# Gathered rows of a graph transformer kernel: stored as two f16 parts by the node stage, in place of being split after the transposes

## The chip, the cores and the metric

The kernel runs on one core of one Trainium2 chip. The metric is the device time of one execution in microseconds (us), median of the runs; the profile is of one further execution. Engines are named as in the profile: PE (TensorE matmul), PEld (its weight loads), DVE (VectorE), ACT (ScalarE), POOL (GpSimd), SP (SyncE, here an issuer of DMAs).

## The reference, cut to what matters

6250 nodes of 256 channels, 100000 edges. One layer is: layer norm; a graph part (messages summed over edges, then a node network of three matmuls with two layer norms of 1024 channels); a linear-attention part; their sum added to x; then a feed-forward part (FFN) that runs only on the rows that a router picks.

```
xn = _layernorm(x)
x = x + gnn(xn, edges) + mix(xn)
# the FFN part, on xn2 = _layernorm(x):
weights = xn2 @ wr + br
_, idx = top_k(weights, 3125);  sel_idx = idx[:3124]
sel = xn2[sel_idx]
h = gelu(sel @ w1 + b1);  y = (h @ w2 + b2) * weights[sel_idx]
x = x + (xn2 with y added at the rows sel_idx)
```

## The kernel before, in words

A program of one launch, with an instruction stream written by hand for each engine and semaphores between them; every engine runs its own stream in order. P is 128, C is 256 channels, H is 1024. It has these stages:

1. Edge stage (the first 1120 us of the span): gathers rows by indirect DMA, builds hidden rows, sums them by matmul with one-hot matrices into the SBUF array `acc` (four planes of 128 partitions by 6400 f32). The attention part runs between its steps.
2. Node stage (1120 to 2022 us): 49 tiles of 128 nodes in NN = 25 groups of two (the last has one). `turns` runs a software pipeline: in step g, layer 1 works on group g, layer 2 on group g-1, layer 3 on g-2 and the tail of the node network on r = g-3. Steps 0 to 2 and 24 to 27 are written out; steps 3 to 23 are a hardware loop of 21 turns, in which addresses and semaphore values come from registers.
3. Picking (2022 to 2086 us): a digit-by-digit search on DVE for the router's threshold, then the indices.
4. FFN stage (2086 us to the end): 25 tiles of picked rows in seven groups of four tiles (the last has one).

In the node stage DVE's order within a step is (`body_n` of the vector block): variance of layer 2 (L1586), `residual(g-3)`, `diagonal` (L1592) for layer 2, `normalise`, `scale` (L1600) and first `split` (L1607 cast, L1609 subtract) of layer 2's result, `join` (L1657), second `split`, variance of layer 1, `finish_rows(g-3)` (L1628, L1667 to L1678), then `diagonal` (L1592) for layer 1, on which PE's `spread` (L1196) waits, `scale` and `split` of layer 1's result. `finish_rows` computes the second layer norm's rows into `rows_u` (L1667), adds them to `xmix` (L1671, semaphore `base_out`), forms the router's dot products (L1675, one multiply-and-reduce for each tile), and copies them to `wr_all` (L1678). PE's order in a step puts `spread` for layer 1 between the third and fourth quarter of layer 2's matmuls (L1168).

POOL adds up squares for the variances (`total`, L670 and L673), takes powers (L662) and adds and multiplies rows (L683 to L696). ACT takes layer results out of PSUM (L874, L880) and applies affine and relu (L889).

SP stores for each group `rows_u` to `chosen_rows[.., 0, :]`, then `xmix` to `chosen_rows[.., 1, :]` and to the output (`store_rows`, L579 to L582), and loads the next group's `xmix` (L574) when these stores have landed. `residual` of the next group (L1638) waits for the same stores, since it overwrites `rows_u`.

In the FFN stage POOL gathers each tile's 2 x 256 f32 words (L709). For each group PE transposes the 256 channels of each tile by matmul with the f32 identity (L1257) into two PSUM banks `psX`, one bank for each half group of two tiles. ACT copies a bank to f16 as the high part (L925); DVE subtracts that from the bank and writes the rest as the low part (L1819, `low_rows`); PE then runs layer 1 of the FFN (L1268) with three products (high-high, high-low, low-high). ACT applies gelu (L934), DVE splits the result (L1840, L1842), PE runs layer 2 (L1281) of the group before, DVE finishes rows (L1852, L1856), POOL scatters them to the output (L715). `weights` (L1828, L1831) computes the picked rows' router weights on DVE.

```
    def turn_rows(g):
        pe.wait_ge(s.sel_in[g], 16 * (width(g) // P))
        ge(pe, s.sT_split, 2 * g)
...
    def ffn1(g):
        pe.wait_ge(s.sT_split, 2 * g + halves(g))
```

Of the kernel before, what the change touches and what calls it, by code (L numbers as in the profile page):

```python
# [23 lines left out]
P = 128  # L24
C = 256
# [88 lines left out]
def gps_kernel(nc, A, out, pl):  # L114
# [44 lines left out]
    with ctx:  # L159
# [106 lines left out]
        def sums(g):  # L266

            return acc[:, 0:CC, ds(g * NW, NW)]

        def hTs(g, part):  # L270

            return accw[:, CC + part:CC + part + 1, ds(g * 2 * NW, 2 * NW)].rearrange("p o (a b) -> p (o a) b", b=NW)
# [22 lines left out]
        sT = [late(2, CC, STG * P, dt=f16) for _ in range(2)]  # L295
        wraw, wsel, wdot, tilef = late(ST), late(ST), [late(C) for _ in range(STG)], late(ST)
        orow, yrow = [late(C) for _ in range(4)], [late(C) for _ in range(2)]
        gbig = Carver(big[:, 0:CC * H + HC * H])
# [19 lines left out]
        psF = [ps[:, b, :] for b in range(4)]  # L318
        psX = [ps[:, 4 + b, :] for b in range(2)]
        psP = [ps[:, 6 + b, 0:C] for b in range(2)]  # L320
# [13 lines left out]
          bit_step pick_step pool_spare dve_spare ws_in ws_stored ws_mid ws_hi ws_lo xmix_done  # L334
          idx_ready sT_ready sT_hi sT_split f1_ready gelu_done
          g_split y2_ready yrow_done orow_done wsel_done""".split()
# [102 lines left out]
        def _(sp):  # L439
# [136 lines left out]
            def store_rows(g):  # L576
                n = tiles_of(g)
                sp.wait_ge(s.xn2_done, g + 1)
                sp.dma_start(chosen_rows[:, ds(2 * g, n), 0, :], rows_u[:, 0:n, :]).then_inc(s.row_stored, 16)  # L579
                sp.wait_ge(s.base_out, g + 1)  # L580
                sp.dma_start(chosen_rows[:, ds(2 * g, n), 1, :], xmix[:, 0:n, :]).then_inc(s.row_stored, 16)
                sp.dma_start(out_rows[:, ds(2 * g, n), :], xmix[:, 0:n, :]).then_inc(s.row_stored, 16)  # L582
# [138 lines left out]
        def _(act):  # L721
# [197 lines left out]
            def take_rows(g):  # L919

                for h in range(halves(g)):
                    n = min(2, width(g) // P - 2 * h) * P
                    act.wait_ge(s.sT_ready, 2 * g + h + 1)
                    ge(act, s.f1_ready, HC * (g - 1))
                    a_.activation(sT[g % 2][:, 0, :, 2 * h * P:2 * h * P + n],  # L925
                                  psX[h].rearrange("p (a b) -> p a b", a=CC)[:, :, 0:n], ACT.Copy).then_inc(s.sT_hi, 1)

            def gelus(g):

                for j in range(HC):  # L930
# [4 lines left out]
                                  bias=fb1c[:, j:j + 1], scale=1 / WS).then_inc(s.gelu_done, 1)  # L935

            for g in range(NG):
                take_rows(g)
                gelus(g)
# [3 lines left out]
        def _(pe):  # L943
# [306 lines left out]
            def turn_rows(g):  # L1250

                pe.wait_ge(s.sel_in[g], 16 * (width(g) // P))
                ge(pe, s.sT_split, 2 * g)
                for h in range(halves(g)):
                    for j in range(2 * h, min(2 * h + 2, width(g) // P)):
                        for c in range(CC):
                            i_ = nc.tensor.transpose(psX[h][:, c * 2 * P + (j % 2) * P:c * 2 * P + (j % 2 + 1) * P],  # L1257
                                                     sel[:, g * STG + j, c * P:(c + 1) * P], ident[:])
                    i_.then_inc(s.sT_ready, 1)

            def ffn1(g):

                pe.wait_ge(s.sT_split, 2 * g + halves(g))
                for j in range(HC):
# [31 lines left out]
        def _(dve):  # L1296
# [365 lines left out]
            def finish_rows(r):  # L1662
# [6 lines left out]
                i_.then_inc(s.xn2_done, 1)  # L1669
                dve.wait_ge(s.xn2_done, r + 1)  # L1670
                v.tensor_tensor(xmix[:, 0:n, :], xmix[:, 0:n, :], rows_u[:, 0:n, :], ALU.add)\  # L1671
# [141 lines left out]

            def low_rows(g):

                for h in range(halves(g)):
                    n = min(2, width(g) // P - 2 * h) * P
                    dve.wait_ge(s.sT_hi, 2 * g + h + 1)
                    v.tensor_tensor(sT[g % 2][:, 1, :, 2 * h * P:2 * h * P + n],  # L1819
                                    psX[h].rearrange("p (a b) -> p a b", a=CC)[:, :, 0:n],  # L1820
                                    sT[g % 2][:, 0, :, 2 * h * P:2 * h * P + n], ALU.subtract).then_inc(s.sT_split, 1)

            def weights(g):

                dve.wait_ge(s.sel_in[g], 16 * (width(g) // P))
                for j in range(width(g) // P):
                    c = g * STG + j
                    v.tensor_tensor_reduce(wdot[j], sel[:, c, 0:C], wrrow, 1.0, 0.0, ALU.mult, ALU.add,  # L1828
                                           wraw[:, c:c + 1]).then_inc(s.wsel_done, 1)
                dve.wait_ge(s.wsel_done, g * (STG + 1) + width(g) // P)  # L1830
                v.tensor_scalar(wsel[:, g * STG:g * STG + width(g) // P], wraw[:, g * STG:g * STG + width(g) // P],  # L1831
                                brc[:], None, ALU.add).then_inc(s.wsel_done, 1)
# [12 lines left out]
            def finish(g):  # L1845

                dve.wait_ge(s.wsel_done, g * (STG + 1) + width(g) // P + 1)
                for j in range(width(g) // P):
# [9 lines left out]

            low_rows(0)
            weights(0)  # L1860
            split_gelu(0)
            for g in range(1, NG + 1):
                if g < NG:
                    low_rows(g)
                    weights(g)
# [61 lines left out]
```

## Time and profile before

| what | value |
|---|---|
| median of 3 runs | 2254.47 us (2250.15 to 2255.07) |
| the profiled execution's own time | 2259.65 us |
| its span, first to last instruction | 2257.8 us |
| mean granted TensorE clock | 0.957 of full |
| busy share PE / DVE / ACT / POOL | 83% / 71% / 48% / 59% |
| chain that ended last, by engine | PE 51%, POOL 14%, issue 11%, DMA 10%, DVE 7% |

The span is what the views of the trace cover; the profiled execution's own time holds 1.85 us more around it, and lies 5.2 us above the median of the runs. Busy shares are averages over stages with different limits, so each stage is to be read by itself.

### The profile page before, as it was taken

To read this page: it belongs to the slowest core of one execution; us is meant where nothing else is said; L and a number is where in the kernel's file an instruction comes from. 1 tells how busy PE (TensorE), PEld (TensorE's weight loads), DVE (VectorE), ACT (ScalarE), POOL (GpSimd) and SP (SyncE) were. 2 spreads that over 40 slices of the span, in tenths; PEclk is the share of its full clock that TensorE was granted. 3 is DMA by queue.
4 is the path that set the end of the run, shared out by engine and by line. 5 is a ranking of instruction groups with operands and counts; after the bars stand their busy time and mean duration, and the time that the engine had idled before them with its cause. 6 is when DMAs were issued, how large, how long until landed. Compare 5 with 4: busy or idle time off the path is not lost.

```text
span 2257.8 us, 54663 instructions
## 1 busy us (share of the span) xinstructions
PE 1878.4 (83%) x18279; PEld 1557.5 (69%) x18279; DVE 1596.0 (71%) x3954; ACT 1093.9 (48%) x2330; POOL 1341.9 (59%) x1351
## 2 busy tenths in 40 slices
PE   0298888888788798997699999999999999941897
PEld 0176666666666677775588888888888888831465
DVE  5687777777777789997436676767766767757664
ACT  5455555555555444444355555665555556510321
POOL 5477777777777777777335564655655656520412
PEclk9999999999999999999799999999999999975899
DMA  5455555555555568787200101101111011020400
GB/s 168 149 147 156 148 150 154 144 156 150 147 153 147 170 211 261 241 266 249 88 1 29 42 28 42 46 28 42 34 40 42 28 42 46 29 90 1 126 22 28
DMA packets 173844, 239.45 MB, mean 106 GB/s; under 512 B 39569, under 2 KB 135953, under 8 KB 173760
## 3 DMA queue, kind: packets, MB, share of 16 engines
q0 software_dynamic: 40816, 112.57, 17.3%
q1 hardware_dynamic: 115088, 106.47, 15.2%
q10 hardware_dynamic: 17856, 19.28, 2.6%
q8 instruction: 55, 0.90, 0.2%
q14 instruction: 29, 0.24, 0.0%
HBM read 188.09 MB, written 50.12 MB: 106 GB/s over the span
## 4 chain that ended last, share of the span: by engine, by line
PE 51%; POOL 14%; issue 11%; DMA 10%; DVE 7%; ACT 3%; SPq 1%; DVEq 1%; POOLq 0%; ACTq 0%
PE ps L1168 23%; POOL arena L645 13%; PE ps L1151 6%; PE ps L1180 6%; DMA arena<-gather_table,arena 6%; PE ps L1036 4%; PE ps L1268 3%; PE ps L1281 3%; PE ps L1138 2%; DMA xn_rows<-arena 1%; DMA arena<-in_src 1%; PE ps L1016 1%; PE ps L1196 1%; ACT big L736 1%; PE ps L1189 1%
## 5 line engine op out<-in xcount | busy, mean ns | idle before, releaser
L645 POOL DMA_INDIRECT arena<-gather_table,arena x784 | 755.8, 964 | 252.9 <-issue 230.6
L1168 PE MATMUL ps<-arena,big 128*128 128x256 f16 x4800 | 537.5, 273 | 0.0
L1036 PE MATMUL ps<-arena 128*128 128x128 f16 x6272 | 402.3, 225 | 135.6 <-DMA arena<-gather_table,arena 104.3
L1168 PEld LDWEIGHTS ps<-arena,big 128*128 128x128 f16 x4800 | 470.6, 98 | 60.6
L1036 PEld LDWEIGHTS ps<-arena 128*128 128x128 f16 x6272 | 372.4, 101 | 180.5 <-issue 113.0
L670 POOL TENSOR_TENSOR arena<-arena 128x512 f32<-128x512 f32 x150 | 202.5, 1350 | 270.8 <-ACT arena L880 265.7
L874 ACT ACTIVATE arena<-ps,b 128x256 f32<-128x256 f32 x400 | 171.8, 494 | 387.6 <-PE ps L1151 180.0
L777 ACT ACTIVATE arena<-ps 128x512 f16<-128x512 f32 x392 | 232.4, 593 | 251.9 <-PE ps L1016 251.8
L1418 DVE SCALAR_TENSOR_TENSOR arena<-ps,arena 128x512 f16<-128x512 f32 x392 | 259.0, 684 | 106.9 <-ACT arena L777 105.2
L762 ACT ACTIVATE ps<-arena 128x512 f32<-128x512 f32 x392 | 235.3, 600 | 103.7 <-DVE arena L1418 100.0
L1016 PE MATMUL ps<-arena 64*128 64x256 f32 x1568 | 226.6, 407 | 9.9 <-ACT ps L762 7.8
L1600 DVE TENSOR_TENSOR arena<-arena,ps 128x512 f32<-128x512 f32 x200 | 124.0, 682 | 99.5 <-PE ps L1196 99.5
L1426 DVE TENSOR_TENSOR acc<-ps,acc 128x512 f32 x196 | 135.0, 689 | 81.7 <-PE ps L1036 63.4
L1411 DVE TENSOR_SCALAR arena<-arena 128x128 f16<-128x128 f32 x784 | 179.0, 305 | 0.8 <-issue 0.2
L1016 PEld LDWEIGHTS ps<-arena 64*128 64x128 f32 x1568 | 137.3, 189 | 57.8 <-issue 28.2
L880 ACT ACTIVATE arena<-ps,b 128x256 f32<-128x256 f32 x400 | 173.4, 506 | 0.0
L662 POOL TENSOR_TENSOR arena<-arena,mh 128x2 f32<-128x2 f32 (+1 forms) x100 | 84.2, 842 | 127.0 <-DVE arena L1586 115.0
L1609 DVE TENSOR_TENSOR arena<-arena 128x1024 f16<-128x1024 f32 x100 | 145.1, 1451 | 3.4
L1151 PE MATMUL ps<-acc,big 128*128 (+1 forms) x1200 | 141.2, 280 | 5.4 <-DVE acc L1580 5.4
L1607 DVE CAST arena<-arena 128x1024 f16<-128x1024 f32 x100 | 76.4, 764 | 93.9 <-PE ps L1168 68.2
L1180 PE MATMUL ps<-big,arena 128*128 128x256 f16 x1176 | 133.9, 274 | 9.3 <-DVE arena L1609 9.3
L1151 PEld LDWEIGHTS ps<-acc,big 128*128 128x128 f16 x1200 | 120.4, 102 | 22.4 <-DVE acc L1580 6.2
(189 smaller groups left out, 2509.1 us busy)
## 6 DMA issues: line engine op xcount, KB each, us to landing
arena<-in_ea SPq DMA_DIRECT2D x196, 128.0 KB
arena<-gather_table,arena POOLq DMA_INDIRECT x784
chosen_rows<-arena SPq DMA_DIRECT2D x48, 256.0 KB, 2.3
arena<-in_wall SPq DMA_DIRECT2D x16, 512.0 KB, 5.4
split_weights<-arena SPq DMA_DIRECT2D x16, 512.0 KB
big<-in_x SPq DMA_DIRECT2D x7, 896.0 KB, 7.1
gather_table<-arena SPq DMA_DIRECT2D x7, 896.0 KB, 4.8
arena<-in_x SPq DMA_DIRECT2D x49, 128.0 KB, 3.2
```

The source lines that it names most:

```text
L645: g.indirect_dma_start(xg[:, e, :], None, table, bass.IndirectOffsetOnAxis(idx[:, e:e + 1].bitcast(mybir.dt.uint32), 0))\
L670: g.tensor_tensor(sq[:, 0, :], sq[:, 0, :], sq[:, b_, :], ALU.add).then_inc(step, 1)
L762: a_.activation(psH[j % 4].rearrange("p (a b) -> p a b", b=C), b1row.unsqueeze(1).broadcast_to((P, PE2, C)), ACT.Copy).then_inc(s.seeded, 1)
L777: a_.activation(hm[j % 4][:, 0, :], psH[j % 4], ACT.Relu).then_inc(s.hi_done, 1)
L880: i_ = a_.activation(sq[:, b_, k * NW:(k + 1) * NW], pZ[b_][:, k * NW:(k + 1) * NW], ACT.Square, bias=b12[:, layer, j:j + 1], scale=scale)
L1016: i_ = mm(psH[(2 * j + h) % 4][:, e * C:(e + 1) * C], ea[h * ED:(h + 1) * ED, j, e * P:(e + 1) * P], ee1[h * ED:(h + 1) * ED, :], start=Fa ...
L1036: i_ = mm(psS[:, c * W:(c + 1) * W], rows, oh[j % 2][:, e, :], start=e == 0 and part == 0, stop=e == GE - 1 and part == 1)
L1151: i_ = mm(pZ[b][:, k * NW:(k + 1) * NW], w1[:, a_, c * H + j * P:c * H + (j + 1) * P], hTs(g, b_)[:, c, :], start=c == 0 and a_ + b_ == 0, ...
L1168: i_ = mm(pZ[b][:, k * NW:(k + 1) * NW], w2[:, a_, c * H + j * P:c * H + (j + 1) * P], aT1[:, b_, c * NW:(c + 1) * NW], start=c == 0 and a ...
L1180: i_ = mm(pY[:, t, :], aT2[:, a_, k * NW + t * P:k * NW + (t + 1) * P], w3[:, b_, k * C:(k + 1) * C], start=k == 0 and a_ + b_ == 0, stop= ...
L1411: i_ = v.tensor_scalar(oh[j % 2][:, e, :], iota, rel[:, ds((i * GPT + j) * GE + e, 1)], None, ALU.is_equal)
L1418: v.scalar_tensor_tensor(hm[j % 4][:, 1, :], psH[j % 4], 0.0, hm[j % 4][:, 0, :], ALU.max, ALU.subtract).then_inc(s.lo_done, 1)
```

## The change

`finish_rows` makes two f16 parts of the second layer norm's rows: a cast of `rows_u` to f16 and a subtraction of it from `rows_u`, both written to a place in `acc` that the group's own sums have left free (`row_parts`). The parts take 2 x 256 x 2 bytes, as many as the f32 row. SP stores these in place of `rows_u`; `xn2_done` counts three steps for each group. In the FFN stage PE transposes the f16 parts with an f16 identity (`ident16`, made once by ACT), four transposes a tile in place of two, into the same two banks viewed as f16. ACT copies both parts of a bank (two instructions in place of one); DVE's `low_rows` goes, with its semaphore `sT_split`, and PE waits for ACT's `sT_hi`. DVE's `weights` first adds the two parts of each tile (four more instructions a group) and takes its dot product from the sum.

```
+        def row_parts(r, n):
+            return accw[:, 0:n, ds(r * 2 * NW, 2 * NW)].rearrange("p t (k c) -> p t k c", k=2)
...
+        ident16, xrow = late(P, dt=f16), [late(C) for _ in range(STG)]
+        selw = sel.rearrange("p t c -> p (t c)").bitcast(f16).rearrange("p (t k c) -> p t k c", t=ST, k=4)
...
-        psX = [ps[:, 4 + b, :] for b in range(2)]
+        psX = [ps[:, 4 + b, :].bitcast(f16).rearrange("p (k c n) -> p k c n", k=2, c=CC) for b in range(2)]
...
             def store_rows(g):
-                sp.wait_ge(s.xn2_done, g + 1)
-                sp.dma_start(chosen_rows[:, ds(2 * g, n), 0, :], rows_u[:, 0:n, :]).then_inc(s.row_stored, 16)
+                sp.wait_ge(s.xn2_done, 3 * (g + 1))
+                sp.dma_start(chosen_rows[:, ds(2 * g, n), 0, :], acc[:, 0:n, ds(g * NW, NW)])\
+                    .then_inc(s.row_stored, 16)
...
             def take_rows(g):
-                    a_.activation(sT[g % 2][:, 0, :, 2 * h * P:2 * h * P + n],
-                                  psX[h].rearrange("p (a b) -> p a b", a=CC)[:, :, 0:n], ACT.Copy).then_inc(s.sT_hi, 1)
+                    for k in range(2):
+                        i_ = a_.activation(sT[g % 2][:, k, :, 2 * h * P:2 * h * P + n], psX[h][:, k, :, 0:n], ACT.Copy)
+                    i_.then_inc(s.sT_hi, 1)
...
+            act.wait_ge(s.w_done, 4 * (NN - 1) + tiles_of(NN - 1) + 2)
+            a_.activation(ident16, ident[:], ACT.Copy).then_inc(s.sT_hi, 1)
...
             def turn_rows(g):
-                ge(pe, s.sT_split, 2 * g)
+                pe.wait_ge(s.sT_hi, 2 * g + 1)
-                        for c in range(CC):
-                            i_ = nc.tensor.transpose(psX[h][:, c * 2 * P + (j % 2) * P:c * 2 * P + (j % 2 + 1) * P],
-                                                     sel[:, g * STG + j, c * P:(c + 1) * P], ident[:])
+                        for k in range(2):
+                            for c in range(CC):
+                                i_ = nc.tensor.transpose(psX[h][:, k, c, (j % 2) * P:(j % 2 + 1) * P],
+                                                         selw[:, g * STG + j, k, c * P:(c + 1) * P], ident16)
...
             def ffn1(g):
-                pe.wait_ge(s.sT_split, 2 * g + halves(g))
+                pe.wait_ge(s.sT_hi, 2 * g + halves(g) + 1)
...
             def finish_rows(r):
                 i_.then_inc(s.xn2_done, 1)
-                dve.wait_ge(s.xn2_done, r + 1)
+                dve.wait_ge(s.xn2_done, 3 * r + 1)
+                parts = row_parts(r, n)
+                v.tensor_copy(parts[:, :, 0, :], rows_u[:, 0:n, :]).then_inc(s.xn2_done, 1)
+                dve.wait_ge(s.xn2_done, 3 * r + 2)
+                v.tensor_tensor(parts[:, :, 1, :], rows_u[:, 0:n, :], parts[:, :, 0, :], ALU.subtract)\
+                    .then_inc(s.xn2_done, 1)
...
-            def low_rows(g):
-                for h in range(halves(g)):
-                    n = min(2, width(g) // P - 2 * h) * P
-                    dve.wait_ge(s.sT_hi, 2 * g + h + 1)
-                    v.tensor_tensor(sT[g % 2][:, 1, :, 2 * h * P:2 * h * P + n],
-                                    psX[h].rearrange("p (a b) -> p a b", a=CC)[:, :, 0:n],
-                                    sT[g % 2][:, 0, :, 2 * h * P:2 * h * P + n], ALU.subtract).then_inc(s.sT_split, 1)
             def weights(g):
                 dve.wait_ge(s.sel_in[g], 16 * (width(g) // P))
+                first = g * (2 * STG + 1)
                 for j in range(width(g) // P):
                     c = g * STG + j
-                    v.tensor_tensor_reduce(wdot[j], sel[:, c, 0:C], wrrow, 1.0, 0.0, ALU.mult, ALU.add,
+                    v.tensor_tensor(xrow[j], selw[:, c, 0, :], selw[:, c, 1, :], ALU.add).then_inc(s.wsel_done, 1)
+                for j in range(width(g) // P):
+                    c = g * STG + j
+                    dve.wait_ge(s.wsel_done, first + width(g) // P)
+                    v.tensor_tensor_reduce(wdot[j], xrow[j], wrrow, 1.0, 0.0, ALU.mult, ALU.add,
                                            wraw[:, c:c + 1]).then_inc(s.wsel_done, 1)
...
-            low_rows(0)
             weights(0)
             split_gelu(0)
             for g in range(1, NG + 1):
                 if g < NG:
-                    low_rows(g)
                     weights(g)
```

## Rows read from the trace of the kernel before

**Rows 1.** The page's chain that ended last, by line, share of the span.

```profile
PE ps L1168 23%; POOL arena L645 13%; PE ps L1151 6%; PE ps L1180 6%; DMA arena<-gather_table,arena 6%; PE ps L1036 4%; PE ps L1268 3%; PE ps L1281 3%; PE ps L1138 2%; DMA xn_rows<-arena 1%; DMA arena<-in_src 1%; PE ps L1016 1%; PE ps L1196 1%; ACT big L736 1%; PE ps L1189 1%
```

**Rows 2.** Windows, node stage: busy us (instructions) of each engine, granted clock, DMA.

```profile
1100.00:1960.00 860.00, 844.58 (x7381) 748.37 (x7381) 571.97 (x1113) 485.02 (x1168) 465.11 (x465) 0.99 0.11 35
```

**Rows 3.** Timeline of one loop turn, around finish_rows: start us, us, engine, line.

```profile
1773.04 0.73 DVE L1667 TENSOR_SCALAR arena<-arena 128x256 f32<-128x256 f32 x2
...
1773.81 0.69 DVE L1671 TENSOR_TENSOR arena<-arena 128x512 f32<-128x512 f32 x1
...
1774.42 0.42 DVE L1675 CUSTOM_DVE_ANT_0 arena<-arena 128x256 f32<-128x256 f32 x1
...
1774.88 0.43 DVE L1675 CUSTOM_DVE_ANT_0 arena<-arena 128x256 f32<-128x256 f32 x1
...
1775.44 0.17 DVE L1678 COPY wr_all<-arena 128x2 f32 x1
1775.52 0.42 DVE L1592 TENSOR_TENSOR arena<-ident,arena 128x256 f32<-128x256 f32 x1
1776.07 1.26 POOL L670 TENSOR_TENSOR arena<-arena 128x512 f32<-128x512 f32 x1 [2.26 <-ACT arena L880]
...
1777.67 0.60 PE L1196 MATMUL ps<-arena,big 128*128 128x256 f32 x2
```

**Rows 4.** Timeline of the same turn, earlier, where DVE and POOL overlap.

```profile
1765.91 1.53 POOL L670 TENSOR_TENSOR arena<-arena 128x512 f32<-128x512 f32 x1
1766.35 2.18 DVE L1609 TENSOR_TENSOR arena<-arena 128x1024 f16<-128x1024 f32 x1
1767.52 1.59 POOL L673 TENSOR_TENSOR arena<-arena 128x256 f32<-128x256 f32 x1
1768.45 1.21 DVE L1657 SCALAR_TENSOR_TENSOR arena<-arena 128x512 f32<-128x512 f32 x1
```

**Rows 5.** Timeline of the same turn, DVE: instructions that write to acc.

```profile
1786.55 0.45 DVE L1578 TENSOR_SCALAR acc<-acc  x1 [0.17 <-DVE acc L1574]
1787.16 0.98 DVE L1580 SCALAR_TENSOR_TENSOR acc<-acc  x1 [0.15 <-DVE acc L1578]
```

**Rows 6.** Timeline in a written-out step, where PE waits for DVE.

```profile
1964.54 0.73 POOL L683 TENSOR_TENSOR arena<-arena 128x256 f32<-128x256 f32 x1
1964.89 0.40 DVE L1621 TENSOR_SCALAR arena<-arena 128x2 f32<-128x2 f32 x1
1965.20 0.41 DVE L1592 TENSOR_TENSOR arena<-ident,arena 128x256 f32<-128x256 f32 x1
...
1965.76 0.45 PE L1196 MATMUL ps<-arena,big 128*128 128x256 f32 x1 [2.85 <-DVE arena L1592]
```

**Rows 7.** Timeline at the node stage's end, last group.

```profile
2012.44 0.42 DVE L1638 SCALAR_TENSOR_TENSOR arena<-ps,arena 128x256 f32<-128x256 f32 x1 [2.12 <-DMA out<-arena]
...
2014.53 0.72 POOL L683 TENSOR_TENSOR arena<-arena 128x256 f32<-128x256 f32 x1 [7.49 <-DMA arena<-mix_rows]
```

**Rows 8.** Groups of the FFN stage by line and shape: busy us, mean ns.

```profile
L1842 DVE TENSOR_TENSOR big<-big 128x512 f16<-128x512 f32 x48 | 33.2, 693 | 1.7
...
L1840 DVE CAST big<-big 128x512 f16<-128x512 f32 x48 | 20.5, 427 | 12.5 <-ACT big L934 7.0
```

**Rows 9.** Timeline of the FFN stage: second group, then a later one.

```profile
2111.53 1.07 ACT L925 ACTIVATE acc<-ps 128x512 f16<-128x512 f32 x2
...
2114.07 0.39 PE L1268 MATMUL ps<-acc,arena 128*128 128x512 f16 x1 [2.29 <-DVE acc L1819]
...
2181.92 1.04 PE L1257 MATMUL ps<-ident,acc 128*128 128x128 f32 x8
...
2182.55 1.08 ACT L925 ACTIVATE acc<-ps 128x512 f16<-128x512 f32 x2 [10.23 <-PE ps L1257]
...
2184.53 0.39 PE L1268 MATMUL ps<-acc,arena 128*128 128x512 f16 x1 [1.58 <-DVE acc L1819]
```

**Rows 10.** Chain that ended last, in time: the last group's 48 matmuls of 128 columns.

```profile
2230.42 3.06 PE ps L1268 x48
```

More of the change, by code:

```diff
@@ L334, in gps_kernel @@
           bit_step pick_step pool_spare dve_spare ws_in ws_stored ws_mid ws_hi ws_lo xmix_done
-          idx_ready sT_ready sT_hi sT_split f1_ready gelu_done
+          idx_ready sT_ready sT_hi f1_ready gelu_done
           g_split y2_ready yrow_done orow_done wsel_done""".split()
@@ L1812, in _ @@
             v.tensor_tensor(selidx, tilef, psIdx[:, 0:ST], ALU.add).then_inc(s.pick_step, 1)
-            def low_rows(g):
-                for h in range(halves(g)):
-                    n = min(2, width(g) // P - 2 * h) * P
-                    dve.wait_ge(s.sT_hi, 2 * g + h + 1)
-                    v.tensor_tensor(sT[g % 2][:, 1, :, 2 * h * P:2 * h * P + n],
-                                    psX[h].rearrange("p (a b) -> p a b", a=CC)[:, :, 0:n],
-                                    sT[g % 2][:, 0, :, 2 * h * P:2 * h * P + n], ALU.subtract).then_inc(s.sT_split, 1)
             def weights(g):
                 dve.wait_ge(s.sel_in[g], 16 * (width(g) // P))
+                first = g * (2 * STG + 1)
                 for j in range(width(g) // P):
                     c = g * STG + j
-                    v.tensor_tensor_reduce(wdot[j], sel[:, c, 0:C], wrrow, 1.0, 0.0, ALU.mult, ALU.add,
+                    v.tensor_tensor(xrow[j], selw[:, c, 0, :], selw[:, c, 1, :], ALU.add).then_inc(s.wsel_done, 1)
[3 more added lines that the diff above has]
+                    v.tensor_tensor_reduce(wdot[j], xrow[j], wrrow, 1.0, 0.0, ALU.mult, ALU.add,
                                            wraw[:, c:c + 1]).then_inc(s.wsel_done, 1)
-                dve.wait_ge(s.wsel_done, g * (STG + 1) + width(g) // P)
+                dve.wait_ge(s.wsel_done, first + 2 * (width(g) // P))
                 v.tensor_scalar(wsel[:, g * STG:g * STG + width(g) // P], wraw[:, g * STG:g * STG + width(g) // P],
@@ L1845, in finish @@
             def finish(g):
-                dve.wait_ge(s.wsel_done, g * (STG + 1) + width(g) // P + 1)
+                dve.wait_ge(s.wsel_done, g * (2 * STG + 1) + 2 * (width(g) // P) + 1)
                 for j in range(width(g) // P):
```

## The prediction

> **What bounds the kernel now.** I read the page's chain first, then the windows by stage, then the timeline around each place that the change touches. The chain is PE's own matmuls for most of the second half: L1168, L1151 and L1180 are the node stage, L1268 and L1281 the FFN [rows 1]. In the node stage PE is busy 844.6 of 860 us at a granted clock of 0.99, DVE only 572 [rows 2]. So a DVE instruction added there costs nothing as long as PE never waits for it, and the question is how near DVE is to making PE wait. The nearest point is `spread` for layer 1: L1592 ends at 1775.94 and PE comes to it (L1196) at 1777.67 [rows 3]. `finish_rows`, where two instructions are added, stands just ahead of L1592 on DVE. In the FFN stage the other case holds: between two groups PE stops (1.58 us, 2.29 in the second group) for transposes that ACT and DVE take out of PSUM [rows 9]. The change replaces work in that stop.
>
> **The node stage, 21 loop turns.** The cast is priced by L1840, 0.43 us for the same shape and types, the subtraction by L1842, 0.69 [rows 8]. Both write to an address from a register, behind a wait for the instruction ahead; instructions of that kind start 0.15 to 0.17 after the end of the one that they wait for [rows 5], where L1671 starts 0.04 after L1667 [rows 3]. L1671 then follows the subtraction without a wait, 0.61 after its start, as L1675 follows L1671 today. So L1671, both L1675, L1678 and L1592 start later by 0.15 + 0.43 + 0.15 + 0.61 - 0.04 = 1.30 us. By that alone L1592 would end at 1777.24 and PE, at 1777.67, would still not wait: slack 1.73, used 1.30.
>
> But the place that they move to isn't free. POOL's L670 runs from 1776.07 to 1777.33, released by ACT, which the change doesn't touch [rows 3]. Elsewhere in the same turn DVE and POOL do not run side by side. L1609 starts at 1766.35 while L670 runs to 1767.44 and takes 2.18 us; L673, issued at 1767.52, ends at 1769.11, 0.58 after L1609's end; L1657, issued at 1768.45, ends 0.55 after that, and takes 1.21 where L1671, of the same size, takes 0.69 alone [rows 3, 4]. Each was held until the other engine's instruction ended, then ran its data time. Even the two-element L1621 took 0.40 and ended with POOL's L683, at 1965.29 against 1965.27 [rows 6].
>
> Now put the late chain into this. The second L1675 moves from 1774.88 to 1776.18, which is 0.11 after L670's start. If L670 holds it, it ends 0.29 after 1777.33 (L1657's 0.55, less 0.26 for half the elements), at 1777.62. L1678 starts 0.13 after that, as today, at 1777.75; L1592 0.08 later, for 0.42, to 1778.25. PE follows a late L1592 by 0.15 [rows 6] or, by the hand-over of other late ones (L1819 to L1268), by some 0.06; so L1196 starts at 1778.31 to 1778.40, a stop of 0.64 to 0.73 us that PE doesn't have today. I take 0.68. What stands behind L1196 on PE (the last quarter of layer 2, the node sums, layer 3) all moves with it, and the next turn starts that much later, so it is paid in each of the 21 turns: 14.3 us. In step 24, written out, there is no address from a register: 0.04 + 0.43 + 0.04 + 0.61 - 0.04 = 1.08 later, so the second L1675 comes before L670 and L1678 and L1592 alone wait for it; 0.3 us. Sum 14.6.
>
> The Trainium skill bears on the one link that no row shows: all 49 instances of L1675 now run clear of POOL. Its page "SBUF — State Buffer", section "Who interferes with whom", says that a DVE instruction with two SBUF inputs contends with a GpSimd instruction that reads SBUF, and that whichever issues first blocks the other fully. L1675 has two SBUF inputs, so by that rule it is held as L1609 was; the trace agrees with the rule for L1609, L1657 and L673.
>
> **The stores.** SP's first store now waits for the third step, so all three stores of a group and the load of the next group's `xmix` move by about 1.1 to 1.3 us; the DMAs keep their sizes. In the loop these feed the next turn's residual some 13 us on, which covers them. At the end nothing does: the last group's residual waits for the output store and POOL's L683 for the `xmix` load behind it [rows 7], so the 1.08 of group 23 is paid in full. In the last group, one tile, the two instructions are on the chain into the picking stage: cast 0.04 + 0.30, subtraction started 0.04 later and followed after 0.34, less the 0.04 of today (estimates: L1840 less 0.13, and the 0.61 between starts less 0.27, for half the elements), 0.68. Together 1.8 us. Without the cover in the loop the stores would cost another 1.1 each turn.
>
> **The FFN stage.** PE: 16 f16 transposes of 128 columns at 3.06/48 = 0.064 [rows 10] are 1.02 us, against 1.04 for eight f32 ones [rows 9]: nothing. ACT: two copies take 1.08, so a start every 0.48 and 0.60 for one; four take 3 x 0.48 + 0.60 = 2.04, and PE may start 0.06 later, 2.10 after ACT's start. Today it is 2184.53 - 2182.55 = 1.98, since DVE's subtraction of the first half overlaps ACT's second copy. So four groups lose 0.1 each, up to 0.2 if the first half bank is ready later: 0.4 to 0.8. In the second group, where DVE came late from splitting gelu, today's 2.54 becomes 2.10: a gain of 0.4 [rows 9]. The one-tile group gains about 0.3 in the same way, the first nothing. Sum 0. No row shows ACT reading an f16 bank; below, half the time for each copy would give back 0.8 in each of six groups, 5 us; above, 0.2 in each. I take L925's own time, the same element count.
>
> ScalarE's page in the Trainium skill ("ScalarE: Activation LUTs", section "What ACT_TABLE_LOAD costs") gives an ACTIVATE with immediate scale 186 ns plus 0.833 ns an element, 16 bit or 32 alike, with 93 ns of overlap back to back. An estimate by it for four copies is 2.17 us, 0.13 more a group than by the row; no run here shows it yet.
>
> DVE in the FFN drops two subtractions (1.3) and adds four additions of about the same sum; they wait only for the gather, so they run in the stop in which `low_rows` ran, before the first gelu. If that cover were gone, 1.4 a group. `ident16` is made while ACT is idle during picking, some 70 us ahead of its use; uncovered 0.3.
>
> **Sum.** 14.6 + 1.8 + 0 = 16.4 us. The profiled execution's own time of 2259.65 would become 2276.0; the runs' median lies 5.2 lower, so I predict 2270.9, +0.73%. For this kernel about 0.2% (4.5 us) is what a measurement can tell from no change.
>
> **The rivals.**
> - Order kept: if the late chain is 0.1 us shorter than I work out, the second L1675 is issued before L670 and holds it instead. Then only L1678 and L1592 wait, L670 ends near 1777.5, L1592 near 1777.86, a stop of 0.3: 22 x 0.3 + 1.8 = 8.4, 2262.9. For it: the margin is 0.11; against: the start gaps in rows 5 are as regular as the loop.
> - L1675 doesn't contend: then only L1678 and L1592 wait for 1777.33, L1592 ends at 1777.68, a stop of 0.07 to 0.16: 2.4 + 1.8, 2258.7, no measurable change. For it: no row shows it held.
> - Not slower at all (the other side): the slack suffices. That is so if L670 doesn't hold L1592; it needs the chain to stay under 1.6 us later. Then only the 1.8 at the end is paid: 2256.3. Against it stand rows 4 and 6.
> - ACT takes an f16 bank in half the time and the stops shrink by 0.8: 5 less than any of these; with the slack sufficing 2251.3, still no measurable change, so faster needs more than I can price.
> - Worse: the chain is later than 1.65, L670 holds the first L1675 too, 0.46 more a turn: 2280.5.
>
> **How the numbers follow.** Chances: my forecast 0.55, its own range 2266 to 2275 (0.64 to 0.73 a turn, FFN -1 to +1, and the runs' own spread of 5); order kept 0.17; no contention of L1675 0.12; slack suffices 0.09; worse 0.04; faster 0.03. The range 2256 to 2276 takes in the order kept and no contention of L1675, and leaves out the last two and about half of the slack sufficing, whose 2256.3 lies on its edge. Slower by over 0.2%: 0.55 + 0.17 + 0.04 = 0.76; same: 0.12 + 0.09 = 0.21; faster 0.03.
>
> **What would show it.** In the profile after, the loop turn grows by 0.6 to 0.7; L1196 shows idle time ended by L1592 in over 20 turns; the second L1675 lasts about 1.4 us and ends 0.3 after L670's end. With the order kept it lasts 0.42 and L670 1.4. In the FFN L1268 waits for ACT's L925, about 1.7 us a group. I would be wrong if L1592 still ends before PE comes, or if POOL's instruction and L1675 overlap freely.

## The result, and the profile after

The changed kernel takes 2274.13 us (median of 4 runs, 2271.2 to 2277.63) where the kernel before takes 2254.77 (4 runs, 2250.15 to 2256.82): ratio 1.0089, 95% interval 1.0068 to 1.0111. It is slower, by 15 to 25 us. The prediction was 2270.9 (2256 to 2276), slower with 0.76. The profiled execution after took 2271.2 us itself, its span is 2269.4, its clock 0.957 as before.

The diff moves the lines of `finish_rows` and around it: L1667 is now L1678, L1671 is L1687, L1675 is L1691, L1678 is L1694, L1592 is L1603, L1196 is L1206, L670 is L677; the new cast is L1683, the new subtraction L1685. Timeline of one loop turn of the kernel after (start us, us, engine, line, tiles; in brackets the idle time before it and what ended that), to be read against [rows 3]:

```profile
1780.44 0.73 DVE L1678 TENSOR_SCALAR arena<-arena 128x256 f32<-128x256 f32 x2
...
1781.32 0.43 DVE L1683 CAST acc<-arena 128x512 f32 x1
...
1781.90 0.69 DVE L1685 TENSOR_TENSOR acc<-arena,acc 128x512 f32 x1
1782.51 0.68 DVE L1687 TENSOR_TENSOR arena<-arena 128x512 f32<-128x512 f32 x1
...
1783.11 0.42 DVE L1691 CUSTOM_DVE_ANT_0 arena<-arena 128x256 f32<-128x256 f32 x1
...
1783.47 1.27 POOL L677 TENSOR_TENSOR arena<-arena 128x512 f32<-128x512 f32 x1 [2.25 <-ACT arena L887]
...
1783.57 1.45 DVE L1691 CUSTOM_DVE_ANT_0 arena<-arena 128x256 f32<-128x256 f32 x1
...
1785.16 0.17 DVE L1694 COPY wr_all<-arena 128x2 f32 x1
1785.24 0.42 DVE L1603 TENSOR_TENSOR arena<-ident,arena 128x256 f32<-128x256 f32 x1
...
1785.80 0.67 PE L1206 MATMUL ps<-arena,big 128*128 128x256 f32 x2 [0.56 <-DVE arena L1603]
```

The second L1691 starts 0.10 us after POOL's L677 and takes 1.45 us instead of 0.43; it ends 0.28 after POOL does. Everything behind it on DVE moves with it, and PE, which came to a finished diagonal before, now waits for L1603. The waits of PE in the node stage up to step 24 (us in total, times, longest) and PE's next two spreads, with the spread of before that closes the turn, say the same for the stage and for the next turn:

```profile
PE ps L1206 <- DVE arena L1603: 11.8, 22, 0.6
```

```profile
1804.12 0.60 PE L1206 MATMUL ps<-arena,big 128*128 128x256 f32 x2
1821.35 0.67 PE L1206 MATMUL ps<-arena,big 128*128 128x256 f32 x2 [0.55 <-DVE arena L1603]
```

Before:

```profile
1812.44 0.60 PE L1196 MATMUL ps<-arena,big 128*128 128x256 f32 x2
```

Before, the view of the waits over the same steps (up to 1960 us) has no line for that wait. A turn takes 1821.35 - 1785.80 = 35.55 us; before, 34.77 (1777.67 to 1812.44). Of the 0.78 more, 0.72 lies between the spread for layer 2 and that for layer 1 (16.51 us before, 17.23 after), 0.07 behind it.

The chain that ended last, by engine, on the page (PE had 51% before, DVE 7%, so part of it now runs over DVE):

```profile
PE 32%; issue 19%; DVE 14%; POOL 12%; ACT 10%; DMA 9%; DVEq 1%; SPq 1%; ACTq 0%; POOLq 0%
```

End of the node stage, the last two groups, to be read against [rows 7]:

```profile
2019.40 0.73 DVE L1678 TENSOR_SCALAR arena<-arena 128x256 f32<-128x256 f32 x2
...
2022.37 0.51 SPq L589 DMA_DIRECT2D out<-arena  x1
...
2025.16 0.42 DVE L1649 SCALAR_TENSOR_TENSOR arena<-ps,arena 128x256 f32<-128x256 f32 x1 [2.23 <-DMA out<-arena]
...
2033.06 0.41 DVE L1678 TENSOR_SCALAR arena<-arena 128x256 f32<-128x256 f32 x1
...
2034.97 0.15 DVE L1694 COPY wr_all<-arena 128x1 f32<-128x1 f32 x1
```

The same places before:

```profile
2007.85 0.74 DVE L1667 TENSOR_SCALAR arena<-arena 128x256 f32<-128x256 f32 x2
...
2009.76 0.50 SPq L582 DMA_DIRECT2D out<-arena  x1
...
2020.32 0.41 DVE L1667 TENSOR_SCALAR arena<-arena 128x256 f32<-128x256 f32 x1
...
2021.57 0.15 DVE L1678 COPY wr_all<-arena 128x1 f32<-128x1 f32 x1
```

The output store L589 is issued 2.97 us after the group's rows are begun (1.91 before: 2007.85 to 2009.76), so the last group's residual, which waits for it, is 1.06 late; in that last group the rows take 1.91 to their last copy (1.25 before: 2020.32 to 2021.57), 0.66 more.

FFN stage, one full group, to be read against the last three lines of [rows 9]:

```profile
2193.51 1.06 PE L1268 MATMUL ps<-acc 128*128 128x128 f16 x16
...
2194.16 2.06 ACT L933 ACTIVATE acc<-ps 128x512 f16<-128x512 f16 x4 [10.24 <-PE ps L1268]
...
2196.28 1.04 PE L1279 MATMUL ps<-acc,arena 128*128 128x512 f16 x4 [1.71 <-ACT acc L933]
```

The sixteen f16 transposes take 1.06 us (eight f32 ones 1.04); PE goes on 2.12 us after ACT's start (1.98 before). DVE is gone from this stop, and ACT alone now fills it.

The FFN's first group is another matter: its 48 matmuls start at a granted clock of 0.50 (1.2 GHz) and end at 1.00 (2.4 GHz) in both traces, and how long they take goes with how long the lower clock lasts. Over their first 5.40 us its mean is 0.50 before (2097.70 to 2103.10) and 0.72 after (2110.60 to 2116.00). Before, then after:

```profile
2097.70 13.21 PE L1268 MATMUL ps<-acc,arena 128*128 128x512 f16 x48 [1.42 <-DVE acc L1819]
```

```profile
2110.59 12.03 PE L1279 MATMUL ps<-acc,arena 128*128 128x512 f16 x48 [1.30 <-ACT acc L933]
```

In the later groups, at a clock of 1.00, the same 48 take 10.56 us in both.

### The profile page after: what moved, and what is told of

Same layout as the page of the kernel before. It is cut to its first block, busy times and chain, and to the rows that moved or that the text cites. A ratio compares the mean times of both kernels' runs of the same rounds, so it can differ in the third digit from the quotient of the medians.

```text
span 2269.4 us, 54945 instructions
## 1 busy us (share of the span) xinstructions
PE 1880.1 (83%) x18329; PEld 1557.3 (69%) x18329; DVE 1642.0 (72%) x4016; ACT 1102.8 (49%) x2344; POOL 1338.8 (59%) x1351
## 4 chain that ended last, share of the span: by engine, by line
PE 32%; issue 19%; DVE 14%; POOL 12%; ACT 10%; DMA 9%; DVEq 1%; SPq 1%; ACTq 0%; POOLq 0%
POOL arena L652 12%; PE ps L1178 8%; PE ps L1190 6%; DMA arena<-gather_table,arena 5%; PE ps L1046 4%; ACT arena L881 3%; PE ps L1279 3%; PE ps L1292 3%; PE ps L1161 2%; PE ps L1148 2%; DVE arena L1618 2%; ACT arena L896 2%; ACT arena L887 2%; DMA xn_rows<-arena 2%; DMA arena<-in_src 1%
## 5 line engine op out<-in xcount | busy, mean ns | idle before, releaser
L677 POOL TENSOR_TENSOR arena<-arena 128x512 f32<-128x512 f32 x150 | 202.6, 1351 | 287.1 <-ACT arena L887 281.7
L1190 PEld LDWEIGHTS ps<-big,arena 128*128 128x128 f16 x1176 | 116.1, 99 | 27.3 <-issue 10.2
```

What stands on the lines that cost most here:

```text
L677: g.tensor_tensor(sq[:, 0, :], sq[:, 0, :], sq[:, b_, :], ALU.add).then_inc(step, 1)
L1190: i_ = mm(pY[:, t, :], aT2[:, a_, k * NW + t * P:k * NW + (t + 1) * P], w3[:, b_, k * C:(k + 1) * C], start=k == 0 and a_ + b_ == 0, stop= ...
```

## Where the time went, in all kernels

These tables hold the kernels of the experiments below too, since each experiment is read from them. Stretches of each profiled span in us: to the first spread; first to last spread; last spread to the FFN's first transpose; from there to the end.

| kernel | edge stage | spreads | to FFN | FFN | span |
|---|---|---|---|---|---|
| before | 1121.8 | 876.2 | 96.3 | 163.5 | 2257.8 |
| after | 1117.4 | 891.9 | 98.1 | 162.0 | 2269.4 |
| node_only | 1116.3 | 892.5 | 98.8 | 163.8 | 2271.4 |
| two_casts | 1118.3 | 881.3 | 98.0 | 163.1 | 2260.7 |
| pool_waits | 1126.4 | 875.0 | 98.6 | 163.4 | 2263.4 |
| late_parts | 1123.8 | 876.2 | 96.6 | 163.1 | 2259.7 |
| pool_more | 1122.5 | 890.6 | 98.3 | 162.6 | 2274.0 |
| late_two | 1122.1 | 875.3 | 96.7 | 159.0 | 2253.1 |

They are read from the first and last starts of two lines in each trace; for the kernel after, the spread and the transposes:

```profile
L1206 PE MATMUL ps<-arena,big x100: 379/382/792, 1117.4 to 2009.3; 128*128 128x256 f32 x100
```

```profile
L1268 PE MATMUL ps<-acc x100: 217/218/314, 2107.4 to 2241.0; 128*128 128x128 f16 x100
```

No kernel changes the edge stage, yet it differs by 10 us from execution to execution. So a single span doesn't decide here; the other three columns do, with a reservation. The column of spreads holds steps 0 to 2, ahead of the first `finish_rows`, which take 64.1 to 64.9 us in these eight traces, and the way from step 25 to the last spread, 31.4 to 33.0; the FFN column holds the first group with its changing clock. So the next table also gives the time from the spread for layer 1 in step 2 to that for layer 2 in step 25. For before it ends at 1965.76 [rows 6] and begins here:

```profile
1186.71 0.60 PE L1196 MATMUL ps<-arena,big 128*128 128x256 f32 x2
```

For the kernel after it begins and ends here:

```profile
1181.46 0.60 PE L1206 MATMUL ps<-arena,big 128*128 128x256 f32 x2
...
1977.51 1.19 PE L1206 MATMUL ps<-arena,big 128*128 128x256 f32 x2 [2.85 <-DVE arena L1603]
```

For one loop turn in each trace, counted from the start of the spread for layer 2 (us): when DVE has written the diagonal for layer 1, and when PE starts the spread for layer 1; then the length of the turn, and the time from step 2 to step 25.

| kernel | diagonal written | spread | turn | step 2 to step 25 |
|---|---|---|---|---|
| before | 14.78 | 16.51 | 34.77 | 779.05 |
| late_parts | 14.81 | 16.51 | 34.76 | 779.05 |
| late_two | 14.82 | 16.52 | 34.76 | 779.05 |
| pool_waits | 16.06 | 16.51 | 34.76 | 779.05 |
| two_casts | 16.48 | 16.63 | 34.95 | 783.29 |
| pool_more | 16.96 | 17.11 | 35.43 | 793.24 |
| node_only | 17.06 | 17.21 | 35.53 | 795.69 |
| after | 17.09 | 17.23 | 35.55 | 796.05 |

The spread starts at 16.51 to 16.52, or 0.14 to 0.15 us after the diagonal, whichever is later. The last column agrees to 0.01 us in the four kernels in which PE doesn't stop, so in it the change costs 17.0 us.

## The experiments

The theory: GpSimd's add for the second layer's sum holds the second multiply-reduce, and only with that does VectorE's delay outgrow its slack. The rivals: VectorE's added time costs by itself, whoever holds whom; or the feed-forward part carries a share.

The ratios and intervals given below are those on record against the kernel before measured beside each run; they are not exactly the quotients of the two medians (for node_only 1.0088, where the medians give 1.0081; for pool_waits 1.0002, where they give 1.0011). Beside the first four kernels, node_only, two_casts, pool_waits and late_parts, the kernel before took 2258.61 us, 3.8 more than beside the changed kernel. All four lie above the range of times that was expected, by 1.2 to 2.6 us; the ratios and the turns decide.

**node_only.** The kernel before, with the two instructions added to `finish_rows`, and the counts of `xn2_done` that go with them.

```
...
+                v.tensor_copy(parts[:, :, 0, :], rows_u[:, 0:n, :]).then_inc(s.xn2_done, 1)
+                dve.wait_ge(s.xn2_done, 3 * r + 2)
+                v.tensor_tensor(parts[:, :, 1, :], rows_u[:, 0:n, :], parts[:, :, 0, :], ALU.subtract)\
+                    .then_inc(s.xn2_done, 1)
```

> The kernel before with the cast and the subtract added to finish_rows; nobody reads the two parts, and the feed-forward part is that of before. Theory: the whole price lies in the node stage. A turn of the loop takes 35.55 us as in the changed kernel (34.77 before), the second multiply-reduce of the loop turn lasts 1.45 us, and with 21 turns at 0.78, 0.3 in the written-out step and 1.1 to 1.8 at the end of the stage the time is 2254.8 + 17.8 = 2272.6 us (2270 to 2275), no less than that of the changed kernel. Rival: the feed-forward part with f16 transposes and four ScalarE copies carries a share of the loss; then this kernel is faster than the changed one by that share, some 3 to 8 us, and lies at 2266 to 2271.

Measured: 2276.86 us against 2258.61 for the kernel before, ratio 1.0088 (1.0069 to 1.0108); the changed kernel had 1.0089. The multiply-reduce (min/median/max of its duration, ns) and two spreads for layer 1:

```profile
L1684 DVE CUSTOM_DVE_ANT_0 arena<-arena x49: 415/419/1444, 1213.7 to 2034.1; 128x256 f32<-128x256 f32 x49
```

```profile
1713.90 0.67 PE L1200 MATMUL ps<-arena,big 128*128 128x256 f32 x2 [0.53 <-DVE arena L1596]
```

```profile
1749.43 0.67 PE L1200 MATMUL ps<-arena,big 128*128 128x256 f32 x2 [0.53 <-DVE arena L1596]
```

The turn is 35.53 us with the FFN of before, and steps 2 to 25 take 16.6 us more than before, of the 17.0 of the changed kernel. The price is in the node stage. The intervals of the two kernels alone leave room for a share of some 6 us in the FFN, the rival. The traces don't: the FFN of the changed kernel takes 162.0 us, that of this kernel 163.8.

**two_casts.** As node_only, but the subtraction is replaced by a second cast that waits for nothing.

```
...
+                v.tensor_copy(parts[:, :, 0, :], rows_u[:, 0:n, :]).then_inc(s.xn2_done, 1)
+                v.tensor_copy(parts[:, :, 1, :], rows_u[:, 0:n, :]).then_inc(s.xn2_done, 1)
```

> As node_only, but in place of the subtract a second cast, which waits for nothing: the second part is a copy of the first, and nobody reads either. VectorE is then later by about 0.15 + 0.43 + 0.43 - 0.1 = 0.9 us in place of 1.30, and the second multiply-reduce is due 0.3 us ahead of GpSimd's add for the second layer's sum, which waits for ScalarE and starts when it did. Theory (the price is the time for which GpSimd's add holds the second multiply-reduce): it lasts 0.42 us again, TensorE's stop ahead of the spread is 0 to 0.3 us, a turn takes 34.8 to 35.05 us and the whole 2255 to 2262 us. Rival (VectorE's added time by itself uses up the slack, whoever holds whom): 0.9 of 1.30 of the price, 0.53 us a turn, a turn of 35.3 us, 2267 us.

Measured: 2264.64 us, ratio 1.0028 (1.0016 to 1.0039), a turn of 34.95. Timeline of one turn:

```profile
1775.03 0.42 DVE L1682 CUSTOM_DVE_ANT_0 arena<-arena 128x256 f32<-128x256 f32 x1
...
1775.43 1.26 POOL L674 TENSOR_TENSOR arena<-arena 128x512 f32<-128x512 f32 x1 [2.25 <-ACT arena L884]
1775.60 1.12 DVE L1685 COPY wr_all<-arena 128x2 f32 x1
1776.63 0.41 DVE L1596 TENSOR_TENSOR arena<-ident,arena 128x256 f32<-128x256 f32 x1
1777.19 0.67 PE L1200 MATMUL ps<-arena,big 128*128 128x256 f32 x2
```

The second multiply-reduce is back at 0.42 us, since it is under way when GpSimd's add starts. The next in line is held in its place: the copy of two columns, 1.12 us instead of 0.17. It ends 0.03 us after the add, where the multiply-reduce ended 0.28 after it, so the diagonal is 1.70 late instead of 2.31, and a turn loses 0.18 us, not the 0.53 of the rival. This is the prediction's "order kept", at a lower price than the 0.3 that was worked out for it, since the add itself isn't delayed. The total is 2.6 us above the top of the expected range: the end of the stage (98.0 us against 96.3) had been left out of that sum, and the kernel before lay 3.8 us higher.

**pool_waits.** The changed kernel; GpSimd's add waits until the diagonal is written.

```
...
+                if do[0] and do[1]:
+                    pool.wait_ge(s.diag1_done, g_ + 1)
                 if do[1]:
                     total(s.z2_out, s.sum2, ...
```

> The changed kernel, but in the turns that hold both layers GpSimd waits ahead of its add for the second layer's sum until VectorE has written the first layer's diagonal. Theory (GpSimd's add holds VectorE's second multiply-reduce): this lasts 0.42 us in every turn, the diagonal is written 1.03 us earlier (1.30 later than before, with 1.73 of slack), TensorE's stop ahead of the spread of the first layer goes, a turn takes 34.8 to 34.9 us, and the time falls from 2274 to 2255 to 2259 us, as far as the add, now some 1 us later, is still in time for its own readers. Rival 1 (the added VectorE time alone): a turn stays at 35.5 us, 2273 us. Rival 2: the add is late for the spread of the second layer, and the stop moves there: 0.5 to 1 us a turn again, 2266 to 2276 us.

Measured: 2260.99 us, ratio 1.0002 (0.9992 to 1.0012). Timeline of one turn:

```profile
1780.02 0.43 DVE L1693 CUSTOM_DVE_ANT_0 arena<-arena 128x256 f32<-128x256 f32 x1
...
1780.67 0.42 DVE L1605 TENSOR_TENSOR arena<-ident,arena 128x256 f32<-128x256 f32 x1
1781.25 1.27 POOL L677 TENSOR_TENSOR arena<-arena 128x512 f32<-128x512 f32 x1 [3.59 <-DVE arena L1605]
1781.54 0.60 PE L1208 MATMUL ps<-arena,big 128*128 128x256 f32 x2
```

VectorE does all that it does in the changed kernel, the diagonal is 1.28 us later than in the kernel before, and PE doesn't stop: the turn is 34.76 us, and steps 2 to 25 take 779.05 us, as before. This is the run that decides: VectorE's added time alone is free, and the hold is the loss. GpSimd's add now starts later, and nothing that sets the turn waits for it. What stays is the end of the stage (98.6 against 96.3).

**pool_more.** The kernel of pool_waits, with three more casts of the rows, read by nobody, in each loop turn.

```
...
+                if not isinstance(r, int):
+                    spare = row_parts(r + 1, n)
+                    v.tensor_copy(spare[:, :, 0, :], rows_u[:, 0:n, :])
+                    v.tensor_copy(spare[:, :, 1, :], rows_u[:, 0:n, :])
+                    v.tensor_copy(parts[:, :, 1, :], rows_u[:, 0:n, :])
```

> The kernel in which GpSimd waits for the first layer's diagonal, with three more casts of the rows, read by nobody, in each of the 21 turns of the loop (0.34 us each, so 1.02 us). It measures the slack that the argument used: the diagonal is then 1.30 + 1.02 = 2.32 us later than in the kernel before. Theory (slack of 1.73 us, and nothing holds VectorE): TensorE stops 0.55 to 0.65 us ahead of the first layer's spread in each turn, a turn takes 35.4 us (34.76 without the casts), and the time is some 13 us above that of the kernel without the casts, 2272 to 2276 us. Rival: the slack is larger than it was read to be, and the turn stays at 34.8 us; or TensorE's stop is longer than the count, because the delayed add of GpSimd is late for the second layer's spread, and the turn is above 35.8 us.

Measured: 2275.79 us (one run, so the turn decides), a turn of 35.43, both as expected. Timeline of one turn:

```profile
1788.46 0.42 DVE L1605 TENSOR_TENSOR arena<-ident,arena 128x256 f32<-128x256 f32 x1
...
1789.03 0.67 PE L1208 MATMUL ps<-arena,big 128*128 128x256 f32 x2 [0.43 <-DVE arena L1605]
```

With nothing held, a diagonal that is 2.18 us late (the count said 2.32; the subtraction here starts 0.46 after its cast, in the changed kernel 0.58) costs 0.60 ahead of the spread and 0.07 behind it. The slack is 2.18 - 0.60 = 1.58 us. The 1.73 that the prediction read off is the gap from the diagonal's end to the spread; the hand-over of 0.15 within it can't be used up. Nor does the add, which now starts at 1789.05, bring a stop of its own: the turn isn't above the count.

**late_parts.** The changed kernel; the cast and the subtraction stand behind the diagonal of layer 1, and the parts have a store and a semaphore of their own.

```
                 if do[0]:
                     diagonal(rs1, s.rstd1, s.diag1_done, g)
+                if do[3]:
+                    make_parts(g - 3)
+                if do[0]:
                     scale(zs1, s.rsb1_ready, s.norm1, g)
```

> The changed kernel with the cast and the subtract moved behind the diagonal of the first layer, into the time in which VectorE waits for TensorE's spread; the parts have a store of their own behind the other two of the group, with a semaphore of its own. Theory (the two instructions cost nothing but by what they delay): the second multiply-reduce lasts 0.42 us, TensorE does not stop ahead of the spread, a turn takes 34.77 us (34.7 to 34.9); what is left of the change is the feed-forward part (162.0 against 163.5 us in the two profiled executions) and up to 1.3 us at the end of the node stage: 2253 to 2257 us. Rival: VectorE has no room behind the diagonal either, GpSimd's add now holds the subtract, and the scaling of the first layer comes late by 0.5 to 1 us a turn: 2265 to 2275 us.

Measured: 2258.22 us, ratio 1.0001 (0.9991 to 1.0011). Timeline of one turn:

```profile
1777.57 0.42 DVE L1612 TENSOR_TENSOR arena<-ident,arena 128x256 f32<-128x256 f32 x1
1777.90 0.42 DVE L1705 CAST acc<-arena 128x512 f32 x1
1778.12 1.33 POOL L685 TENSOR_TENSOR arena<-arena 128x512 f32<-128x512 f32 x1 [2.26 <-ACT arena L896]
1778.47 1.52 DVE L1707 TENSOR_TENSOR acc<-arena,acc 128x512 f32 x1
1779.69 0.60 PE L1215 MATMUL ps<-arena,big 128*128 128x256 f32 x2
...
1780.33 2.48 DVE L1620 TENSOR_TENSOR arena<-arena,ps 128x512 f32<-128x512 f32 x4 [0.33 <-PE ps L1215]
```

GpSimd's add still holds a DVE instruction, now the subtraction (1.52 us instead of 0.69). But DVE then has 0.33 us to spare before PE gives it the spread, so nothing is late, and the end of the stage costs 0.3 instead of 1.8. With this the change costs nothing, and gains nothing either: 163.1 us of FFN against 163.1 to 163.8 in the three traces that have the old one. Of the 1.5 us that the expectation took from the FFN of the changed kernel's trace (162.0 against 163.5), 1.2 were the clock in its first group.

**late_two.** The late parts, and in the FFN VectorE copies the second bank while ScalarE copies the first.

```
...
+                dve.wait_ge(s.sT_ready, 2 * g + 2)
+                ge(dve, s.f1_ready, HC * (g - 1))
+                for k in range(2):
+                    i_ = v.tensor_copy(sT[g % 2][:, k, :, 2 * P:2 * P + n], psX[1][:, k, :, 0:n])
+                i_.then_inc(s.part_stored, 1)
```

> The kernel with the late parts, and in the feed-forward part VectorE copies the two parts of the second bank while ScalarE copies those of the first. Theory: in each of the six full groups TensorE waits for four ScalarE copies in a row (2.06 us); ScalarE keeps two (about 1.05 us), and VectorE starts its two some 0.4 us after ScalarE, as soon as it is through with the tile before, and takes 0.43 to 0.69 us for one (the cast and the old subtract from the bank): TensorE goes on 1.3 to 1.8 us after ScalarE's start in place of 2.12, the group period of 23.64 us falls by 0.3 to 0.8, and the whole is 2 to 5 us below that of the late parts alone, 2253 to 2256 us where the kernel before has 2258.6. Rival: VectorE is still busy with the outputs of the group before, or both engines hold one another at the banks; the period stays at 23.5 to 23.7 us and the time at 2258.

Measured: 2254.22 us (11 runs) against 2257.11 for the kernel before (15 runs), ratio 0.9989 (0.9979 to 0.9998). Timeline of the stop between two groups, and the group before it:

```profile
2180.84 10.54 PE L1289 MATMUL ps<-acc,arena 128*128 128x512 f16 x48 [0.89 <-ACT acc L941]
...
2202.34 1.09 ACT L941 ACTIVATE acc<-ps 128x512 f16<-128x512 f16 x2 [10.24 <-PE ps L1277]
...
2202.79 0.76 DVE L1856 COPY acc<-ps 128x512 f16<-128x512 f16 x2
...
2203.64 8.60 PE L1289 MATMUL ps<-acc,arena 128*128 128x512 f16 x39 [0.90 <-ACT acc L941]
```

PE goes on 1.30 us after ACT's start (2.12 in the changed kernel) and the group period is 2203.64 - 2180.84 = 22.80 us (23.64). The gain of 0.84 stands in four of the six full groups; ahead of the second, PE still goes on only 0.05 us sooner than in the changed kernel. The FFN takes 159.0 us, 3 to 5 less than in the others, and the time lies in the expected range. The stretches behind the edge stage are 5.0 us shorter than those of the kernel before; 0.7 of that is in steps 0 to 2 and 0.4 in the first group's matmuls at the lower clock, so the change makes some 3.9. This version beats both kernels, the one before by 0.5 to 4.7 us. The gain comes with two engines that take the parts out of PSUM; whether the f32 transposes of before, with their copies divided otherwise, would gain as much was not tried.

## Why the prediction was right

- **The count of 1.30 us.** From the start of L1678 to that of L1687 it is 2.07 us, 0.77 before: 1.30 as worked out. The slack of 1.73 against which it was held was read 0.15 too large (1.58 by pool_more), without harm, since 1.30 is below both.
- **The order, 0.11 us.** The issue came 0.10 after GpSimd's add. This was the step with the least margin, a tenth of a microsecond, and two_casts shows its other side: there the price of steps 2 to 25 is 4.2 us in place of 17.0.
- **The hold.** No row of before showed a multiply-reduce held. It is held as the other two-input instructions were: 1.45 us, ending 0.28 after the add (0.29 expected). By the Trainium skill, page "SBUF — State Buffer", section "Who interferes with whom", a DVE instruction with two SBUF inputs and GpSimd's reads block one another; the trace agrees, with this instruction at 1.45 us instead of 0.43.
- **The stop.** 0.72 us, counted as the delay of the spread, near the top of the range of 0.64 to 0.73 (0.68 taken), in 21 turns, and 0.32 in step 24 (1946.33 to 1963.17 against 1934.97 to 1951.49), 0.3 expected. What was missed is 0.07 a turn: after a late diagonal the two matmuls of the spread take 0.67 us, not 0.60. Steps 2 to 25 grew by 17.0 us; the term was 14.6. Of the 2.4 between, 1.5 are the 0.07 and 0.8 the stop. First to last spread grew by 15.7 only, since steps 0 to 2 and the way behind step 25 came out 0.8 and 0.5 us shorter in this trace.
- **The stores.** 1.06 + 0.66 = 1.7 by the two places, 98.1 - 96.3 = 1.8 by the stretch (98.0 to 98.8 in the five kernels that make the parts there); 1.8 expected. In the loop they stayed covered: the stop and the 0.07 leave nothing of the turn's 0.78 to them.
- **The FFN.** 0.14 more a group (2.12 against 1.98; 0.1 to 0.2 expected), less in the second group, where PE goes on 2.11 after ACT's start instead of 2.54 (2.10 expected). The stage came out 1.5 us shorter in this trace, but 1.2 of that is the clock in the first group (12.03 against 13.21 us for the same 48 matmuls). From the start of the transposes to PE going on, the first group gained 0.2, the second 0.4 and the last 0.4 us, and four others lost 0.15 each: 0.4 less in all, where the term was 0. Over all traces with this FFN the stage takes 162.0 to 163.4 us against 163.1 to 163.8. ACT takes an f16 bank no faster than an f32 one: 598 ns the median of 512 elements, 0.60 priced. The estimate by the Trainium skill, page "ScalarE: Activation LUTs", section "What ACT_TABLE_LOAD costs", was 2.17 us for four copies; the trace shows 2.06, so the estimate is 0.11 too high; the row-based sum said 2.04.
- **The sum.** 17.0 + 1.8 - 0.4 = 18.4 us by the stretches that the change touches, 16.4 predicted. The medians differ by 19.4, with 15 to 25 in the interval. So the mechanism held at each step, and the forecast came out 3.0 low, 2.4 of it from the loop's term; the 1.0 between 18.4 and 19.4 isn't assigned. The two profiled executions differ by only 11.6 us (2269.4 - 2257.8), since the edge stage, which nothing touches, was 4.4 shorter in the second, steps 0 to 2 by 0.8 and the FFN's first group by 1.2. The price is to be read from the stretches, not from the two spans.

The rival by which VectorE's slack suffices named its own condition, that GpSimd's add doesn't hold the chain, and pool_waits and late_parts show it true once the hold is gone or off the path: 1.0002 and 1.0001.

## What to carry to other kernels

An instruction added on an engine with slack is to be costed by the place where its followers land, not by the sum of times against the slack: here 1.30 of 1.58 us of slack were free, and landing 0.10 us behind a GpSimd instruction cost 1.02 us more. Ask which instruction of the other engine starts in the new window, and whether that one can wait, or whether the added work can go behind the one that somebody waits for. And when the fast path has two engines on one stop, look at what a change leaves to each: moving DVE out of the FFN's stop gave nothing until DVE got half of the copies back.

## What the runs showed of the hardware that had not been expected

- A DVE copy of two columns, 0.17 us by itself, took 1.12 behind GpSimd's add (two_casts), so a small instruction is held like a large one. What the hold costs goes by when the instruction is issued: 1.02 for the multiply-reduce issued 0.10 after the add, 0.95 for the copy 0.17 after it, 0.83 for the subtraction 0.35 after it. Each is what was left of the add (1.17, 1.09 and 0.98 us) less 0.14 to 0.15.
- A spread whose diagonal comes late takes 0.67 us for its two matmuls instead of 0.60, also where PE shows no idle time ahead of it (two_casts). So a stop costs 0.07 more than the delay of the spread's start, and about 0.23 more than the idle time that PE shows ahead of it (0.55 in the changed kernel, 0.43 in pool_more). The weight load of the spread goes with it: the load starts 0.10 us ahead of the first matmul before, and 0.03 ahead when the diagonal is late. Before, then after:

```profile
1777.57 0.30 PEld L1196 LDWEIGHTS ps<-arena,big 128*128 128x128 f32 x2
```

```profile
1785.77 0.30 PEld L1206 LDWEIGHTS ps<-arena,big 128*128 128x128 f32 x2 [0.81 <-issue]
```

  Counted to the load, the delay is 0.79 us in the changed kernel, 0.67 in pool_more and 0.19 in two_casts, and the turns are longer by 0.78, 0.66 and 0.18. That the load is the cause was not tested by itself.
- DVE takes two f16 copies of 512 elements out of PSUM in 0.76 us, where ACT takes 1.09 for two.
